# DIN attention on one core: the last two blocks' weighted sums through TensorE, and their layer 3 behind the last layer 2

**Trace summary.** One profiled execution on the slowest core, in us unless ns is written; L12 is line 12 of the kernel. 1 busy time (PEld: TensorE's weight loads), 2 busy tenths in 40 slices (PEclk: granted clock), 3 DMA queues, 4 the chain that ended last, 5 costly groups with the idle time before them and its releaser, 6 DMA issues.

```text
span 286.3 us, 5499 instructions
## 1 busy us (share of the span) xinstructions
PE 253.4 (89%) x2084; PEld 75.2 (26%) x2084; DVE 237.9 (83%) x331; ACT 151.9 (53%) x257; POOL 193.7 (68%) x125
## 2 busy tenths in 40 slices
PE   4658999999999999999999999999999999987200
PEld 1313332232322322323223223222232232222000
DVE  3499999797897997988979979879799799549596
ACT  2003378556664675566647655756486558556200
POOL 2000000059989799799898997998979979976650
PEclk9997999999999999999999999999999999999955
DMA  7989999999999999999999999899999962503100
GB/s 120 171 123 184 172 166 252 226 150 335 161 230 263 174 319 151 155 328 154 238 254 184 326 169 203 258 177 237 238 173 331 176 243 60 235 0 96 51 0 18
DMA packets 216749, 53.68 MB, mean 187 GB/s; under 512 B 209556, under 2 KB 210068, under 8 KB 216724
## 3 DMA queue, kind: packets, MB, share of 16 engines
q1 hardware_dynamic: 211640, 52.70, 83.5%
q10 hardware_dynamic: 5084, 0.64, 1.5%
HBM read 53.20 MB, written 0.13 MB: 186 GB/s over the span
## 4 chain that ended last, share of the span: by engine, by line
PE 84%; DVE 9%; SPq 2%; DMA 1%; ACT 1%; issue 1%; DVEq 0%; ACTq 0%
PE pA L389 31%; PE pL L415 16%; PE pB L399 16%; PE pL L422 9%; PE pB L435 8%; DVE mix_v L637 3%; PE pB L445 3%; DVE pA L644 2%; DVE X L541 1%; DMA proj_b<-in_L_rec_proj_b 1%; SPq L210 1%; SPq L221 1%; DVE X L550 1%; ACT G L286 1%; DVE HidA L676 0%
## 5 line engine op out<-in xcount | busy, mean ns | idle before, releaser
L519 POOL TENSOR_TENSOR mix<-mix 128x260 f32<-128x260 f32 (+5 forms) x51 | 96.9, 1900 | 5.2 <-POOL acc L512 0.5
L286 ACT ACTIVATE G<-pL,bias 128x512 f32<-128x512 f32 x100 | 60.6, 688 | 70.4 <-PE pL L422 70.4
L277 ACT ACTIVATE HidA<-HidA,VA 128x512 f32<-128x512 f32 x100 | 67.0, 725 | 34.0 <-DVE HidA L676 34.0
L676 DVE TENSOR_TENSOR HidA<-pA,UA 128x1024 f32<-128x1024 f32 x50 | 60.7, 1213 | 24.1 <-PE pA L389 23.3
L508 POOL TENSOR_TENSOR mix<-seq_sb,E 128x4096 f32<-128x4096 f32 (+3 forms) x13 | 77.2, 5940 | 4.9 <-ACT E L314 4.6
L550 DVE SCALAR_TENSOR_TENSOR X<-pT,P_pair,X 128x512 f32<-128x512 f32 x100 | 69.9, 739 | 0.2
L541 DVE STREAM_TRANSPOSE X<-squares 128x1024 f32<-128x1024 f32 x50 | 61.7, 1234 | 0.0
L389 PE MATMUL pA<-X,w_seq 64*64 64x512 f32 x400 | 55.1, 621 | 4.2 <-DVE HidA L676 3.7
L389 PE MATMUL pA<-X,w_sb 64*64 64x512 f32 x400 | 53.5, 606 | 0.0
L506 POOL MEMSET masked<- 128x64 f32 x11 | 1.7, 151 | 71.2 <-ACT E L314 71.2
L415 PE MATMUL pL<-HidA,w2A 64*64 64x512 f32 x400 | 48.6, 601 | 0.0
(11 more groups left out here) (90 smaller groups left out, 108.2 us busy)
## 6 DMA issues: line engine op xcount, KB each, us to landing
squares<-in_L_rec_sequence_emb SPq DMA_DIRECT2D x98, 256.0 KB, 4.7
seq_sb<-in_L_rec_sequence_emb SPq DMA_DIRECT2D x12, 2048.0 KB, 9.3
seq_sb<-in_L_rec_sequence_emb SPq DMA_DIRECT2D x1, 1024.0 KB, 5.2
squares<-in_L_rec_sequence_emb ACTq DMA_DIRECT2D x2, 256.0 KB, 6.3
mask_i<-in_r_mask SPq DMA_DIRECT2D x1, 400.0 KB, 5.2
tgt_sb<-in_L_rec_target_emb SPq DMA_DIRECT2D x1, 128.0 KB, 2.2
out_dram<-result SPq DMA_DIRECT2D x1, 128.0 KB, 2.0
w_sb<-in_L_rec_w ACTq DMA_DIRECT2D x1, 80.0 KB, 3.1
```

The costliest lines, as they stand in the source:

```text
L277: last = nc.scalar.activation(h, h, ACT.Tanh, scale=0.5, bias=VA[:, 4 * u + i:4 * u + i + 1])
L286: nc.scalar.activation(G[p % NG][:, :], pL2[p % 4][:, :], ACT.Tanh, scale=0.5, bias=bias2[:, 0:1])\
L519: nc.gpsimd.tensor_tensor(mix[:, 0:k, 0:n, :], mix[:, 0:k, 0:n, :], mix[:, 0:k, n:2 * n, :], ALU.add)\
L676: nc.vector.tensor_tensor(HidA[u % NZA][:, :, :], pA[:, :].rearrange("p (i b) -> p i b", i=2), UA[:, :].unsqueeze(1).to_broadcast([P, 2, 5 ...
```

**Starting point.**

- median of 3 runs: 289.61 us (289.15 to 290.76)
- the profiled execution: 288.42 us
- its span, first to last instruction: 286.3 us
- mean granted TensorE clock: 0.968 of full
- TensorE busy: 253.4 us (89% of the span)
- VectorE busy: 237.9 us (83%)
- GpSimd busy: 193.7 us (68%)
- ScalarE busy: 151.9 us (53%)

**Reference program.**

```python
tgt = concat([tgt, pos]) @ proj_w + proj_b
din = concat([tgt, seq, tgt - seq, tgt * seq], axis=-1)      # (512, 200, 256)
h = sigmoid(din @ w1 + b1)                                   # 80 units
h = sigmoid(h @ w2 + b2)                                     # 40 units
score = (h @ w3 + b3)[..., 0]
score = where(mask == 0, -1e9, score)
attn = softmax(score, axis=-1)
out = einsum('bs,bsd->bd', attn, seq)                        # (512, 64)
```

**Patch.** In the last two blocks (11 and 12) VectorE no longer reduces its products over the steps. `last_products(c)` writes them in two halves by steps, in the order in which they are read, to `mix_v[0]` and `mix_v[1]`. `add_products(c, part)` on TensorE multiplies each step's products [128 x 3 x 64] with the unit matrix and accumulates over the steps in a bank of its own (`sums`, the free pL2[2] and pL2[3]): 8 + 8 matmuls for block 11, 4 + 4 for block 12. `last_sums(c)` forms the denominator, scales acc, and adds TensorE's sum. Block 10 keeps `share_sum`.

The loops end after n = 25 on TensorE and ScalarE, after n = 24 on VectorE, and what followed is written out: TensorE does layer 2 of group 24, then layer 3 of blocks 11 and 12, both transposes, the additions; VectorE does `share_sum(10)`, both softmaxes, all products, then the sums. Scores of block 12 get banks of their own (`bank3`, `bank_st`: pL2[0] and pL2[1]), and there are two `rows`. The transposes of block 12 still wait for the softmax of block 11 (s_soft).

```diff
--- before.py
+++ after.py
@@ -58,7 +58,6 @@
 
 
     L2_LAG, L3_LAG, ST_LAG = 1, 2, 3
-    END = NGRP + ST_LAG
 
     seq_v = seq.rearrange("(q p) s d -> p q s d", p=P)
     seq_sq = seq.rearrange("(r k) (m i) (h d) -> i h r k m d", r=TILE, i=2, h=2)
@@ -126,24 +125,32 @@
         HidA = [sb(f"HidA{r}", [P, 2, 512]) for r in range(NZA)]
         HidB = [sb(f"HidB{r}", [P, 512]) for r in range(NZB)]
         G = [sb(f"G{r}", [P, 512]) for r in range(NG)]
-        rows = sb("rows", [P, 512])
+        rows = [sb(f"rows{r}", [P, 512]) for r in range(2)]
         masked = [sb(f"masked{r}", [P, Q, BLK + 1]) for r in range(2)]
         shifted = [sb(f"shifted{r}", [P, Q, BLK + 1]) for r in range(2)]
         E = [sb(f"E{r}", [P, Q, BLK + 1]) for r in range(NE)]
         mix = sb("mix", [P, Q, BLK, D + 1])
-        mix_v = sb("mix_v", [P, MOST * D * BLK])
+        mix_v = [sb("mix_v0", [P, MOST * D * BLK]), sb("mix_v1", [P, MOST * D * BLK // 2])]
         acc = sb("acc", [P, Q, D + 1])
         inv = sb("inv", [P, Q, 1])
         result = sb("result", [P, Q, D])
         pA = ps("pA", 1024)
         pB = ps("pB")
-        pL3, pST = pB[:, :], pB[:, :]
         pT = ps("pT")
         pL2 = [ps(f"pL2{i}") for i in range(4)]
+        def bank3(c):
+            return pB if c < NBLK - 1 else pL2[0]
+        def bank_st(c):
+            return pB if c < NBLK - 1 else pL2[1]
+        sums = {NBLK - 2: pL2[2], NBLK - 1: pL2[3]}
         s_seq = [sem(f"seq_loaded{r}") for r in range(RING)]
         s_sq = [sem(f"squares_loaded{r}") for r in range(SQRING)]
...
@@ -202,6 +212,10 @@
         def part_v(c):
             k = Q - KEPT[c]
             return shared_bank[c][:, 256:256 + k * (D + 1)].rearrange("p (q d) -> p q d", q=k)
+
+        def products_v(c):
+            n, k = steps_of(c), Q - KEPT[c]
+            return mix_v[c - NBLK + 2][:, 0:k * n * D].rearrange("p (q s d) -> p q s d", q=k, s=n)
 
         block = ctx.enter_context(nc.Block())
 
...
@@ -286,7 +300,27 @@
                 nc.scalar.activation(G[p % NG][:, :], pL2[p % 4][:, :], ACT.Tanh, scale=0.5, bias=bias2[:, 0:1])\
                   .then_inc(s_g, 1)
 
-            for n in range(END):
+            def copy_rows(c):
+                act.wait_ge(s_l3, c + 1)
+                if c >= 2:
+                    act.wait_ge(s_st, c - 1)
+                nc.scalar.activation(rows[c % 2][:, :].rearrange("p (r k) -> p r k", k=SQ),
+                                     bank3(c)[:, :].rearrange("p (k r) -> p r k", r=TILE), ACT.Identity,
+                                     bias=bias3[:, 0:1]).then_inc(s_rows, 1)
+
+            def exponentials(c):
+                act.wait_ge(s_soft, SOFT * c + 3)
+                w = steps_of(c) + 1
+                k = KEPT.get(c, Q)
+                if k < Q:
+                    if c > SHARED:
+                        act.wait_ge(s_za, NQ)
+                    nc.scalar.activation(exp_v(c), shifted[c % 2][:, k:Q, 0:w], ACT.Exp).then_inc(s_exp_v, 1)
+                if c >= NE:
+                    act.wait_ge(s_sum, c - NE + 1)
+                nc.scalar.activation(E[c % NE][:, 0:k, 0:w], shifted[c % 2][:, 0:k, 0:w], ACT.Exp).then_inc(s_exp, 1)
+
+            for n in range(NGRP + L2_LAG):
                 g = n - L2_LAG
                 if 0 <= g < NGRP:
                     act.wait_ge(s_zb, g + 1)
@@ -295,28 +329,20 @@
                 if n < NGRP:
                     first_units(2 * n)
                 c = block_of_last_group(n - L3_LAG)
-                if c is not None:
-                    act.wait_ge(s_l3, c + 1)
-                    if c > 0:
-                        act.wait_ge(s_st, c)
-                    nc.scalar.activation(rows[:, :].rearrange("p (r k) -> p r k", k=SQ), pL3.rearrange("p (k r) -> p r k", r=TILE), ACT.Identity, bias=bias3[:, 0:1]).then_inc(s_rows, 1)
+                if c is not None and c < NBLK - 2:
+                    copy_rows(c)
                 c = block_of_last_group(n - ST_LAG)
-                if c is not None:
-                    act.wait_ge(s_soft, SOFT * c + 3)
-                    w = steps_of(c) + 1
-                    k = KEPT.get(c, Q)
-                    if k < Q:
-                        if c > SHARED:
-                            act.wait_ge(s_za, NQ)
-                        nc.scalar.activation(exp_v(c), shifted[c % 2][:, k:Q, 0:w], ACT.Exp).then_inc(s_exp_v, 1)
-                    if c >= NE:
-                        act.wait_ge(s_sum, c - NE + 1)
-                    nc.scalar.activation(E[c % NE][:, 0:k, 0:w], shifted[c % 2][:, 0:k, 0:w], ACT.Exp).then_inc(s_exp, 1)
+                if c is not None and c < NBLK - 2:
+                    exponentials(c)
                 if 0 <= g < NGRP:
                     for j in range(4):
                         second_layer(4 * g + j)
                 if n < NGRP:
                     first_units(2 * n + 1)
+            copy_rows(NBLK - 2)
+            copy_rows(NBLK - 1)
+            exponentials(NBLK - 2)
+            exponentials(NBLK - 1)
 
         @block.tensor
         def _(pe):
@@ -425,14 +451,14 @@
 
             def layer3(c, groups):
                 pe.wait_ge(s_zb, groups)
-                if c > 0:
+                if 0 < c < NBLK - 1:
                     pe.wait_ge(s_soft, SOFT * c)
                 pe.wait_ge(s_g, last_pair(c) + 1)
                 per = pairs_of(c) // NT
                 for k in range(per):
                     for j in range(NT):
                         p = c * BLK // 2 + j * per + k
-                        last = nc.tensor.matmul(pL3[j * TILE:(j + 1) * TILE, :], w3s[:, k, :], G[p % NG][:, :],
+                        last = nc.tensor.matmul(bank3(c)[j * TILE:(j + 1) * TILE, :], w3s[:, k, :], G[p % NG][:, :],
                                                 start=(k == 0), stop=(k == per - 1))
                 last.then_inc(s_l3, 1)
 
@@ -442,23 +468,35 @@
                     pe.wait_ge(s_soft, SOFT * c)
                 pe.wait_ge(s_rows, c + 1)
                 for q in range(Q):
-                    last = nc.tensor.transpose(pST[:, q * P:(q + 1) * P], rows[:, q * P:(q + 1) * P], ident[:, :])
+                    last = nc.tensor.transpose(bank_st(c)[:, q * P:(q + 1) * P], rows[c % 2][:, q * P:(q + 1) * P],
+                                               ident[:, :])
                 last.then_inc(s_st, 1)
 
             setup_targets()
             setup_biases()
             setup_layer1_bias()
-            for n in range(END):
+            def add_products(c, part):
+
+                n, k = steps_of(c) // 2, Q - KEPT[c]
+                pe.wait_ge(s_prod, 2 * (c - SHARED - 1) + part + 1)
+                for x in range(n):
+                    last = nc.tensor.matmul(sums[c][:, 0:k * D].rearrange("p (q d) -> p q d", q=k), ident[:, :],
+                                            products_v(c)[:, :, part * n + x, :], start=(part == 0 and x == 0),
+                                            stop=(part == 1 and x == n - 1))
+                if part == 1:
+                    last.then_inc(s_added, 1)
+
+            for n in range(NGRP + L2_LAG):
                 if n < NGRP:
                     layer1_first(2 * n)
                 if n == 0:
                     pe.wait_ge(s_vset, U_SET)
                 c = block_of_last_group(n - ST_LAG)
                 if c is not None:
-                    transpose_scores(c, min(n, NGRP))
+                    transpose_scores(c, n)
                 c = block_of_last_group(n - L3_LAG)
-                if c is not None:
-                    layer3(c, min(n, NGRP))
+                if c is not None and n < NGRP:
+                    layer3(c, n)
                 g = n - L2_LAG
                 if 0 <= g < NGRP:
                     layer2_first(g)
@@ -476,6 +514,13 @@
                     if c is not None:
                         pe.wait_ge(s_soft, SOFT * (c + 1))
                     layer1_last(n)
+            layer3(NBLK - 2, NGRP)
+            layer3(NBLK - 1, NGRP)
+            transpose_scores(NBLK - 2, NGRP)
+            transpose_scores(NBLK - 1, NGRP)
+            for c in (NBLK - 2, NBLK - 1):
+                for part in range(2):
+                    add_products(c, part)
 
         @block.gpsimd
         def _(pool):
@@ -626,32 +671,64 @@
 
                 n, q0 = steps_of(c), KEPT[c]
                 k = Q - q0
-                done = PART * (c - SHARED)
                 e, part = exp_v(c), part_v(c)
-                prod = mix_v[:, 0:k * D * n].rearrange("p (q d s) -> p q d s", q=k, d=D)
+                prod = mix_v[0][:, 0:k * D * n].rearrange("p (q d s) -> p q d s", q=k, d=D)
                 dve.wait_ge(s_exp_v, c - SHARED + 1)
                 dve.wait_ge(s_seq[c % RING], 16 * (c // RING + 1))
-                dve.wait_ge(s_sum, SHARED if c == SHARED or KEPT[c - 1] == q0 and c > SHARED + 1 else c)
-                if done:
-                    dve.wait_ge(s_part, done)
+                dve.wait_ge(s_sum, c)
```

(64 more changed lines are left out.)

2 lines of the change are left out of this document (1 added, 1 removed).

**Outcome.** The kernel now needs 1.3% less time.

The changed kernel takes 285.5 us (median of 4 runs, 284.55 to 287.8), the kernel before beside it 289.94 (289.15 to 290.76): a ratio of 0.9865, interval 0.9822 to 0.9907, so 1.3% faster (the ratio is estimated from all the runs; the quotient of the two medians is 0.985). The forecast was 284.2, with a range of 283.0 to 287.5.

A forecast was written before the change was run, and what follows sets the result against it. The prediction took VectorE alone to bound the last 16 us; 1.0 us from the order and 4.4 from the sum on TensorE save 5.4, taking the median from 289.61 to 284.2 us, range 283.0 to 287.5.

The forecast's parts named there:

- the likeliest case: Whole kernel: full TensorE clock and products at the contiguous-store rate give 283.2 to 285.2 us; chance 0.55.
- rival (a): Pause before TensorE's additions: clock falls to half for a while, 285.2 to 287.5 us; chance 0.24.
- The order: Layer 3 behind the last layer 2, counted from the last `layer1_last` start: layer 2 ends 1.67 us earlier, gain 1.0 us.
- The products: VectorE's half products of blocks 11 and 12, stored in reading order: 1.75, 1.75, 0.95 and 0.95 us.
- rival (c): VectorE's products: the store is not what slows them, products take 2.91 and 1.70 us, total 285 to 287; chance 0.07.
- TensorE's sum: Additions of blocks 11 and 12: 24 matmuls of 0.32 us at full clock, weight loads hidden, 7.7 us.
- Rival (d): TensorE's additions: weight loads are not hidden, 4.8 us more, total 288.5 to 290 us; chance 0.06.
- The sum of it: Whole tail: 1.0 us from the order and 4.4 from summing on TensorE, together 5.4 us.
- The clock: Pause before the additions, 2.5 us after the transposes: full clock expected; it can fall if transposes don't hold it.
- The size of the fall: TensorE's additions: 3.1 us at half rate cost 1.6 us; one more such stretch gives 287.4.
- Rival (b): TensorE's additions: clock falls before them and they never lift it, 15.4 us, total about 292 us; chance 0.08.
- The median: Whole kernel: 284.2 us forecast, against a median of 289.61 before the change.

**Why the prediction was right, and where not.**

The time lies in the range, but for the likeliest case the forecast was 1.3 us too low, and what the profile shows is rival (a). That the median still lies near the forecast is in part luck: it mixes executions with and without a fall, and with an early and a late rise of the clock at the start.

- **The order.** Layer 2 was to end 5.94 us after the anchor (260.95 against 255.01), softmax 12 to start at 11.89; measured 5.99 and 11.92. The gain of 1.0 us is confirmed by the run of the order alone (0.95), and its cause, the chain of the two softmaxes through TensorE, by the run without the wait (0.68 back).
- **The products.** Lower end taken, 1.75 and 0.95 us; measured 5.13 for the four with their overlaps, 1.74 to 1.75 and 0.94 to 0.95 each. That the store is the reason was argued from one row; the run with plain stores in the kernel before shows it (3.35 and 1.75 us), so rival (c) is out.
- **TensorE's sum.** 0.16 us an instruction and hidden weight loads: 7.7 us and 0.17 forecast, 8.07 measured at full clock. Rival (d) is out. Its start, 14.39 after the anchor, came at 14.37.
- **The sum of it** at full clock, 28.85 - 23.5 = 5.4 us, is what the runs with a filled pause show (23.48, 23.50).
- **The clock** is the step that failed. The prediction read the two falls of the trace (3.4 us after the last work each time) as if a pause had to last that long, and since the new pause is 2.5 us behind the transposes gave 0.55 to the full clock and tied a fall to the question whether transposes hold it. Both were wrong. In the changed kernel the clock fell 1.2 us after the last transpose, in the one with plain stores 2.05 us after it; and transposes held it as matmuls did, in the one profile that tried them. With the pause of 2.5 us open the clock fell in all five profiles with a sum on TensorE, in or just behind the pause, and in none of the four in which it was filled. Two runs without a fall (mean clock 1.00, spans 282.7 and 282.6) show that an open pause allows the fall and does not force it; what decides in an execution stays open.
- **The size of the fall** was 1.6 us for one stretch; measured 1.7 (twice) and 2.6 to 2.7 (three times). Rival (b), that the additions never lift it, is out: the clock rose again each time, 3.5 to 5.6 us after the first addition.
- **The median.** 5.4 less some 2.7 in the executions with a fall leaves 2.7 to 5.4; 289.94 - 285.5 = 4.4. How often an execution falls can't be told from the times alone, because they differ by as much with the rise of the clock at the start (2.3 us between the two profiles).

**What to carry to other kernels.**

Work moved to TensorE behind a pause has to be costed at both levels of its clock, and the pause ahead of it belongs to the sum: filling a pause of 2.5 us with matmuls or transposes that nobody reads was worth 2.7 us between the profiles here, as much as the change itself kept without it (2.6). Moving a step from the store to the read of a reduction wins nothing on VectorE (about 0.65 ns an element either way); TensorE with a unit matrix takes the values as they lie, and adding halves on VectorE would too, which was not run. And where executions differ before the changed stretch, compare the profiles from an event that the change doesn't touch, not by their spans.

**What the hardware showed that I had not expected.**

In the five profiles with an open pause of 2.5 us the granted clock fell 1.0, 1.1, 1.2, 2.6 and 3.5 us after the last transpose; in the last two the additions had begun by then (0.1 and 1.0 us before). Transposes held it as well as matmuls, in one profile. At the start of the kernel it stayed at half through 12 us of TensorE work without a pause, for a reason that the runs here do not settle. Executions with such a late rise reach the last `layer1_last` at 256.6 to 257.3 us, the others at 254.6 to 255.0, in all twelve profiles.
